# Graph attention on one core: leaky ReLU as one ScalarE pass, masking moved from TensorE to VectorE, engine loops unrolled

### Which function is being tuned?

```python
def _L0_gnn_ref(x, adj, h):
    return (1.0 - 0.1) * (adj @ x) + 0.1 * h

def _L1_gnn_ref(X, A, W, b, a_s, a_r):
    H = X @ W.T + b
    s = H @ a_s
    r = H @ a_r
    e = jax.nn.leaky_relu(A * s + A * r.T, negative_slope=0.2)
    masked = jnp.where(A > 0, e, -9000000000000000.0)
    att = jax.nn.softmax(masked, axis=1)
    return att @ H

x = _layernorm(x + _L0_gnn_ref(x, adj, L0_gnn_h), axis=-1)
x = _layernorm(x + _L1_gnn_ref(x, adj, L1_gnn_W, ...), axis=-1)
```

### Which lines change?

It does five things. `leak` and `leaky` become one ScalarE Prelu pass over each chunk, with the logits scaled by 1/MASKED_BY. Of the four chunks only chunk 0 (`MIXED`) keeps the mask matmul; chunks 1 to 3 (`PLAINS`) are masked by VectorE after `logits`, exponentiated in rows by ScalarE with a scale of -MASKED_BY, and then only transposed. Of the eight quotas of a tile VectorE copies the fourth out of PSUM (`copy_quota`) and ScalarE the other seven. The order of stages within a tile is new on ScalarE and VectorE. All loops, in both stages, become straight code.

```diff
+    MIXED = 0
+    PLAINS = range(1, CHUNKS)
+    DVE_QUOTA = 3
+    ACT_QUOTAS = QPT - 1
...
-        def leak(act, i, e, c):
+        def leaky(act, i, e, c):
             wait_apart(act, (p_turned, (i - 2) * QPT + (c + 1) * QPC))
-            act.activation(t[e][:, chunk(c)], r_wide[:, chunk(c)], ACT.Identity, scale=SLOPE,
-                           bias=leak_cols[:, bass.ds(i, 1)]).then_inc(leak_done, 1)
-        def leaky(dve, i, e, c):
-            dve.wait_ge(leak_done, i * CHUNKS + c + 1)
-            dve.scalar_tensor_tensor(out=t[e][:, chunk(c)], in0=r_wide[:, chunk(c)],
-                                     scalar=sr_cols[:, bass.ds(i, 1), 0], in1=t[e][:, chunk(c)],
-                                     op0=ALU.add, op1=ALU.max).then_inc(leaky_done, 1)
+            act.activation(t[e][:, chunk(c)], r_wide[:, chunk(c)], ACT.Prelu, scale=1.0 / MASKED_BY,
+                           bias=leak_cols[:, bass.ds(i, 1)], alpha=SLOPE).then_inc(leaky_done, 1)
...
-                with eng.Fori(0, GROUPS // 2 - 1) as u:
-                    group(2 * u + 1, 2 * u, 1)
-                    group(2 * u + 2, 2 * u + 1, 0)
-                group(GROUPS - 1, GROUPS - 2, 1)
+                for g in range(1, GROUPS):
+                    group(g, g - 1, g % 2)
...
-                with eng.Fori(0, (TILES - 4) // TURNS) as u:
-                    for k in range(TURNS):
-                        step(TURNS * u + 2 + k, k % 2)
-                for e in range(2):
-                    step(TILES - 2 + e, e)
+                for i in range(TILES):
+                    step(i, i % 2)
...
+                        if c == MIXED:
+                            sp.wait_ge(edges_done, i)
+                            sp.wait_ge(logits_done, (i - 1) * CHUNKS + c + 1)
                         else:
...
+                            sp.wait_ge(masked_done, (i - 1) * len(PLAINS) + c)
...
-                    if q // QPC == PLAIN:
+                    if q // QPC == MIXED:
+                        act.activation(pt[:, q % 2], quota_ps[:, q % 2], ACT.Exp, scale=MASKED_BY).then_inc(exp_done, 1)
...
+                def plain(i, e, c):
                     act.wait_ge(bias_done, i + 1)
...
+                    act.wait_ge(masked_done, i * len(PLAINS) + c)
+                    act.activation(t[e][:, chunk(c)], t[e][:, chunk(c)], ACT.Exp, scale=-MASKED_BY,
                                    bias=shift_bias[:, e:e + 1]).then_inc(plain_exp, 1)
...
+                    ahead = {3: 2, 5: 3}
+                    beyond = {6: 0, 7: 1}
+                    for q in range(QPT):
+                        if q != DVE_QUOTA:
                             probabilities(i, q)
...
+                        if q % QPC == QPC - 1 and q // QPC + 1 in PLAINS:
+                            plain(i, e, q // QPC + 1)
+                        if q in ahead and not is_last(i):
+                            leaky(act, i + 1, 1 - e, ahead[q])
+                        if q in beyond and not (isinstance(i, int) and i >= TILES - 2):
+                            leaky(act, i + 2, e, beyond[q])
...
+                def mask(i, e, c):
+                    wait_apart(dve, (logits_done, i * CHUNKS + c + 1))
+                    dve.scalar_tensor_tensor(out=t[e][:, chunk(c)], in0=chunk_slot[:, c], scalar=0.0,
+                                             in1=t[e][:, chunk(c)], op0=ALU.is_le, op1=ALU.subtract)\
+                        .then_inc(masked_done, 1)
...
+                def copy_quota(i):
+                    dve.wait_ge(p_turned, i * QPT + DVE_QUOTA + 1)
+                    dve.wait_ge(q_used, i * QPT + DVE_QUOTA - 1)
+                    dve.tensor_copy(pt[:, DVE_QUOTA % 2], quota_ps[:, DVE_QUOTA % 2]).then_inc(copied, 1)
...
+                        copy_quota(i)
+                        return
+                    logits(dve, n, o, 0)
+                    finish(denominators)
+                    edges(n, o)
+                    finish(residual)
+                    logits(dve, n, o, 1)
+                    finish(statistics)
+                    mask(n, o, 1)
+                    finish(moments)
+                    copy_quota(i)
+                    logits(dve, n, o, 2)
+                    mask(n, o, 2)
+                    logits(dve, n, o, 3)
+                    shifts(n, o)
+                    mask(n, o, 3)
...
+                    c = q // QPC
                     if q == 0:
+                        pe.wait_ge(edges_done, i + 1)
                         pe.wait_ge(shift_done, i + 1)
...
+                    elif q % QPC == 0:
+                        pe.wait_ge(plain_exp, i * len(PLAINS) + c)
                     for n in range(QB):
                         col = (q * QB + n) * P
                         to = quota_ps[:, q % 2, n * P:(n + 1) * P]
...
+                        if c != MIXED:
...
-                    pe.wait_ge(exp_done, i * QPT + q + 1)
+                    if q == DVE_QUOTA:
+                        pe.wait_ge(copied, i + 1)
+                    else:
+                        pe.wait_ge(exp_done, i * ACT_QUOTAS + q + (1 if q < DVE_QUOTA else 0))
```

More of the change, by code:

```diff
@@ L120, in gnn_kernel @@
         r_wide = sb("r_wide", [P, N])
-        one = sb("one", [P, 1])
         Haug = sb("Haug", [P, NB, HC])
@@ L171, in gnn_kernel @@
         leak_cols_done = sem("leak_cols_done")
-        leak_done = sem("leak_done")
         leaky_done = sem("leaky_done")
@@ L182, in wait_apart @@
         def wait_apart(eng, *waits):
[L185 to L192, removed]
+            for s, value in waits:
+                wait(eng, s, value)
         def chunk(c):
             return slice(c * CW, (c + 1) * CW)
-        def leak(act, i, e, c):
+        def leaky(act, i, e, c):
             wait_apart(act, (p_turned, (i - 2) * QPT + (c + 1) * QPC))
-            act.activation(t[e][:, chunk(c)], r_wide[:, chunk(c)], ACT.Identity, scale=SLOPE,
-                           bias=leak_cols[:, bass.ds(i, 1)]).then_inc(leak_done, 1)
-        def leaky(dve, i, e, c):
-            dve.wait_ge(leak_done, i * CHUNKS + c + 1)
-            dve.scalar_tensor_tensor(out=t[e][:, chunk(c)], in0=r_wide[:, chunk(c)],
-                                     scalar=sr_cols[:, bass.ds(i, 1), 0], in1=t[e][:, chunk(c)],
-                                     op0=ALU.add, op1=ALU.max).then_inc(leaky_done, 1)
+            act.activation(t[e][:, chunk(c)], r_wide[:, chunk(c)], ACT.Prelu, scale=1.0 / MASKED_BY,
+                           bias=leak_cols[:, bass.ds(i, 1)], alpha=SLOPE).then_inc(leaky_done, 1)
         def logits(dve, i, e, c):
@@ L214, in logits @@
             dve.tensor_tensor_reduce(out=t[e][:, chunk(c)], in0=chunk_slot[:, c], in1=t[e][:, chunk(c)],
-                                     scale=1.0, scalar=LEAST_SHIFT if c == 0 else high[:, e, c - 1:c],
+                                     scale=1.0, scalar=LEAST_SHIFT / MASKED_BY if c == 0 else high[:, e, c - 1:c],
                                      op0=ALU.mult, op1=ALU.max,
@@ L336, in _ @@
                                    base=0, pattern=[[-1, P]], channel_multiplier=1).then_inc(ident_done, 1)
-                pool.memset(one[:, :], 1.0)
                 pool.memset(power[:, :], -0.5).then_inc(ident_done, 1)
@@ L359, in _ @@
                 rows_in(0)
-                with pool.Fori(1, GROUPS) as g:
+                for g in range(1, GROUPS):
                     rows_in(g)
@@ L436, in _ @@
                 for c in range(EARLY):
-                    leak(act, 0, 0, c)
+                    leaky(act, 0, 0, c)
                 for stage in (norm, move_x1t, move_r):
@@ L535, in _ @@
                 dve.wait_ge(cols_done, GROUPS - 1)
-                dve.tensor_scalar(leak_cols[:, 0:NB - SUB], sr_cols[:, 0:NB - SUB, 0], SLOPE, None, ALU.mult)\
+                dve.tensor_scalar(leak_cols[:, 0:NB - SUB], sr_cols[:, 0:NB - SUB, 0], 1.0 / MASKED_BY, None, ALU.mult)\
                     .then_inc(leak_cols_done, 1)
@@ L539, in _ @@
                     stage(GROUPS - 1)
-                leaky(dve, 0, 0, 0)
                 logits(dve, 0, 0, 0)
-                leaky(dve, 0, 0, 1)
                 move_heads(GROUPS - 1)
@@ L545, in _ @@
                 dve.wait_ge(cols_done, GROUPS)
-                dve.tensor_scalar(leak_cols[:, NB - SUB:NB], sr_cols[:, NB - SUB:NB, 0], SLOPE, None, ALU.mult)
+                dve.tensor_scalar(leak_cols[:, NB - SUB:NB], sr_cols[:, NB - SUB:NB, 0], 1.0 / MASKED_BY, None, ALU.mult)
             @block.tensor
@@ L645, in gnn_kernel @@
         edges_done = sem("edges_done")
-        sign_done = sem("sign_done")
-        signed_done = sem("signed_done")
+        masked_done = sem("masked_done")
         shift_done = sem("shift_done")
@@ L651, in gnn_kernel @@
         plain_exp = sem("plain_exp")
-        plain_done = sem("plain_done")
+        copied = sem("copied")
         exp_done = sem("exp_done")
@@ L667, in gnn_kernel @@
             t.append(sb("t1", [P, N], F32, L1))
```

(86 more changed lines are left out.)

### What does the profiler show before the change?

One profiled execution on the slowest core, in us unless ns is written; L12 is line 12 of the kernel. 1 busy time (PEld: TensorE's weight loads), 2 busy tenths in 40 slices (PEclk: granted clock), 3 DMA queues, 4 the chain that ended last, 5 costly groups with the idle time before them and its releaser, 6 DMA issues.

```text
span 2934.8 us, 59319 instructions
## 1 busy us (share of the span) xinstructions
PE 2661.2 (91%) x21061; PEld 2411.9 (82%) x21061; DVE 2498.0 (85%) x3141; ACT 2019.8 (69%) x2115; POOL 568.1 (19%) x440
## 2 busy tenths in 40 slices
PE   6898989787989888869999999999999999999999
PEld 5677767676767666759999999999999999999998
DVE  6787878676878778789998999999999999999995
ACT  4555545454545545568888888888888888888885
POOL 0000000000000000013332233333223333322332
PEclk9999999899989999979999999999999999999999
DMA  9999999898999989944444444444444444444441
GB/s 242 234 245 227 240 209 249 202 226 204 252 227 232 236 198 240 239 164 179 179 173 165 157 163 176 178 172 171 176 161 161 170 179 178 172 170 165 167 165 72
DMA packets 367017, 566.14 MB, mean 193 GB/s; under 512 B 17424, under 2 KB 255120, under 8 KB 333968
## 3 DMA queue, kind: packets, MB, share of 16 engines
q1 hardware_dynamic: 358800, 541.19, 64.8%
q0 software_dynamic: 7936, 20.98, 2.2%
HBM read 553.72 MB, written 8.39 MB: 192 GB/s over the span
## 4 chain that ended last, share of the span: by engine, by line
PE 54%; issue 1%; ACT 0%; DVE 0%; POOL 0%; ACTq 0%; DVEq 0%; POOLq 0%
PE ps L921 32%; PE ps L911 12%; PE ps L912 6%; PE ps L909 4%; ACT pt L759 0%; DVE t L214 0%; DVE t L207 0%; DVE edge L806 0%; POOL o L743 0%; POOL out_x L746 0%; POOL rstd L740 0%; ACTq L180 0%; DVE y L836 0%; DVE st L841 0%; DVE shift L812 0%
## 5 line engine op out<-in xcount | busy, mean ns | idle before, releaser
L921 PE MATMUL ps<-Haug,pt 128*128 128x129 f32 x8192 | 1020.8, 277 | 23.3 <-ACT pt L759 23.3
L921 PEld LDWEIGHTS ps<-Haug,pt 128*128 128x128 f32 x8192 | 955.9, 191 | 30.9 <-ACT pt L759 26.4
L207 DVE SCALAR_TENSOR_TENSOR t<-r_wide,sr_cols,t 128x2048 f32<-128x2048 f32 x256 | 594.3, 2338 | 19.8 <-ACT t L201 10.0
L911 PE MATMUL ps<-ident,t 128*128 128x128 f32 x3072 | 569.0, 279 | 45.2 <-issue 31.4
L581 PE MATMUL ps<-ah,xh 128*128 128x512 f32 x1024 | 470.9, 460 | 93.3 <-DVE al L474 76.9
L388 ACT CAST ah<-ps 128x512 fp32r<-128x512 f32 x576 | 337.2, 586 | 313.6 <-PE ps L569 247.4
L912 PE MATMUL ps<-shift,edge 128*128 128x128 bf16 x3072 | 547.5, 220 | 0.0
L759 ACT ACTIVATE pt<-ps 128x1024 f32<-128x1024 f32 x384 | 393.7, 1025 | 187.4 <-PE ps L912 187.4
L201 ACT ACTIVATE t<-r_wide,leak_cols 128x2048 f32<-128x2048 f32 x256 | 512.4, 2003 | 1.1 <-PEq L221 1.1
L911 PEld LDWEIGHTS ps<-ident,t 128*128 128x128 f32 x3072 | 433.3, 141 | 81.2 <-issue 34.0
L214 DVE CUSTOM_DVE_ANT_0 t<-a_ring,t,high 128x2048 f32<-128x2048 f32 x192 | 450.1, 2344 | 11.1 <-DVE high L214 11.1
(11 more groups left out here) (73 smaller groups left out, 2402.5 us busy)
## 6 DMA issues: line engine op xcount, KB each, us to landing
a_ring<-in_adj SPq DMA_DIRECT2D x400, 1024.0 KB, 6.2
a_ring<-in_adj SPq DMA_DIRECT2D x448, 256.0 KB, 8.4
xg<-in_x POOLq DMA_DIRECT2D x16, 256.0 KB, 5.8
hg<-in_L_gnn_h POOLq DMA_DIRECT2D x16, 256.0 KB, 9.0
x_scratch<-x POOLq DMA_DIRECT2D x16, 256.0 KB, 8.1
x1r<-x_scratch POOLq DMA_DIRECT2D x64, 64.0 KB, 4.0
out_x<-o POOLq DMA_DIRECT2D x64, 64.0 KB, 3.8
Haug<-in_x SPq DMA_DIRECT2D x9, 256.0 KB, 6.6
```

What stands on the lines that cost most here:

```text
L207: dve.scalar_tensor_tensor(out=t[e][:, chunk(c)], in0=r_wide[:, chunk(c)], scalar=sr_cols[:, bass.ds(i, 1), 0], in1=t[e][:, chunk(c)], op0 ...
L911: pe.matmul(to, t[e][:, col:col + P], ident[:, :], is_transpose=True, start=True, stop=False)
L921: last = pe.matmul(ps[:, OUT + e, 0:HC], pt[:, q % 2, n * P:(n + 1) * P], Haug[:, blk, :], start=(blk == 0), stop=(blk == NB - 1))
```

### What were the times without the change?

| what | value |
|---|---|
| median of 3 executions | 2936.0 us (2930.57 to 2936.28) |
| span of the profiled execution | 2934.8 us |
| TensorE matmul busy, whole span | 2661.2 us (91%) |
| VectorE busy, whole span | 2498.0 us (85%) |
| ScalarE busy, whole span | 2019.8 us (69%) |
| DMA share and rate, 340 to 1340 us | 0.92, 221 GB/s |
| DMA share and rate, 1500 to 2000 us | 0.47, 172 GB/s |
| TensorE granted clock, 340 to 1340 us / 1500 to 2000 us | 0.93 / 1.00 |

### What happened to the run time?

About level: a run takes 0.43% more time than it did.

The changed kernel took 2949.82 us (median of 20 executions, 2927.93 to 2970.59) against 2936.75 us for the kernel before (20 executions): a ratio of 1.0043, 95% interval 1.0023 to 1.0063. It is a little slower. The profiled execution took 2941.58 us, with a span of 2939.9 us.

What follows compares the result with a forecast made beforehand. The prediction took TensorE to bound the attention and summed 2936 - 8 (attention) - 20 (first stage's loops) = 2908 us, range 2850 to 2965 us; faster by over 0.2% had 0.70.

Steps and rivals of the forecast that it cites:

- a term of nothing in its sum: First stage: beyond 20 us off for loop boundaries, the sum 2936 - 8 - 20 had no term for its loads.
- The attention: Over 64 tiles: a tile goes from 25.43 to 25.3 us, gaining only about 8 us.
- two waits of 1.4 us for row exponentials: TensorE idles at chunks 1 and 3 of each tile until ScalarE's row exponential is done, adding 2.9 us a tile.
- the forecast's way to a slower kernel: ScalarE late at chunk 2 too: third wait of 1.4 us, tile 26.7 us, about 2997 us; slower given 0.21.
- The gain in matmuls: Attention: four mixed quotas turned plain save 4 x 0.53 us, TensorE's tile going from 24.55 to 22.4 us.
- The first stage's loops: Loop boundaries cost VectorE 41.1 us of issue; half counted, as transfers go on through part of it: 20 us saved.

### Why was the prediction wrong?

The forecast was 2908 us, faster; the change measured slower, 2949.82 against 2936.75 us. The main cause is not in what the change does to the arithmetic. Dropping the unused 4-byte tile `one` moved the ring into which `adj` is loaded by 32 bytes, and the first stage, which waits for that data, became slower. With the tile put back and nothing else, the changed kernel runs at 0.9714 of the kernel before instead of 1.0043, 2870.21 against 2953.37 us on one chip. The placement costs 80 us between the medians as they stand (2949.82 and 2870.21 us, on two chips) and about 97 us by the two ratios, since the kernel before is 17 us slower on the second chip as well. With the ring alone shifted by 32 bytes, the kernel before went from 2953.37 to 3039.53 us, 86 us. The prediction listed what the change removes as matmuls, passes and loops, and took each load of the first stage to cost what it did, a term of nothing in its sum; that step failed.

How it works, as far as the runs show it: packets of 512 bytes take 51.8 ns in the changed kernel and 44.1 ns with the tile put back, packets of 2048 bytes 116 and 113 ns, and the rate in the first stage falls from 235 to 222 GB/s. TensorE's granted clock falls with it, from 0.97 to 0.94, and its waits for the ring grow, from 39.1 to 58.7 us (340 to 1200 us). The clock is not the main carrier: with the ring alone shifted it was 0.93 against 0.94 in the kernel before, while a group of the first stage took 8% longer (83.3 against 77.1 us). The Trainium skill, in "DMA: Bandwidth & Descriptors", section "How a descriptor splits into AXI transactions", says that a transfer is cut into transactions of 256 bytes in beats of 32 bytes, and that one which starts off a 256-byte boundary begins its first transaction at the boundary below, so that the bytes ahead of its start cost beats too. By this rule of the Trainium skill a 512-byte piece would take 23 beats instead of 16 in the changed kernel, whose ring starts 224 bytes past such a boundary (44% more), and 17 beats with the ring alone shifted, 32 bytes past one (6% more); both are estimates from that section. The traces agree that a start off the boundary costs, but not with these sizes: 51.8 and 51.1 against 44 ns, 18% and 16% more, nearly the same for both. The Trainium skill words its rule for what a transaction reads, and here the ring is written. Which boundary counts here no run tells, since both shifted rings start 32 bytes past a multiple of 64 and nothing else was tried.

The attention was forecast rightly, the mechanism included. A tile was to go from 25.43 us to 22.4 us of TensorE work plus two waits of 1.4 us for row exponentials, 25.3 us; it takes 25.20 us, with two waits of 1.19 us and a slower turn (1.09 instead of 0.87 us) behind each. ScalarE did not become late at the middle chunk, which was the forecast's way to a slower kernel. The gain in matmuls is given back: with the old attention and straight code in both stages the kernel took 2832.01 us, 38 us less than the changed kernel with its tile put back, which agrees with 64 x (25.20 - 24.55) = 42 us. So the new masking and its order are a loss beside the loops' removal, which is worth 60 us in the attention (2891.58 to 2832.01 us).

The first stage's loops were mis-sized. The forecast counted half of VectorE's 41.1 us of issue, 20 us, on the ground that transfers go on meanwhile. Straight code in the first stage alone gave 62 us (2953.37 to 2891.58 us). Transfers do go on in the six pauses, at 255 to 276 GB/s, but behind each of them they run at 88 to 98 GB/s for 7 to 9 us, with TensorE's granted clock at 0.50 to 0.52; from 340 to 1200 us on the whole they run at 226 GB/s. How much of the 62 us each of these makes stays open. The Trainium skill, in "Runtime: NRT & Kernel Launch", section "Instruction fetch mechanics", says that a taken branch whose target is not in the window already fetched waits for a DMA fetch. The trace agrees with that reading as far as it goes: idle time without a releaser stood at the loops' boundaries, 2.22 us at one in the attention and up to 7.2 us in the first stage, and vanished in straight code, and from 340 to 1200 us the instruction queues moved 89 packets with the loops and 58 with the first stage straight. That it was the fetch was not tested.

Set beside the forecast's terms, in us: the attention gave -22 (loops -60, new order +38) where -8 was forecast, the first stage's loops -62 where -20 was, and the placement +97 where nothing was. The sum is +13 of 2953.37, the measured 0.43%. It closes by construction and is no check, because the last term is worked out from the two ratios. That 2949.82 us still lies within the stated range of 2850 to 2965 us is luck: errors of opposite sign nearly cancel.

### What carries over to other kernels?

Removing a tile, however small, can move all that is placed behind it (here 4 bytes moved the ring by 32): after such a change compare the addresses of the buffers that transfers write to, and the median landing time of the same issue, before blaming the code. In a stage that waits for data, keep such buffers where small packets were fast, with a pad if need be. And price each part of a change by itself: here the two removals of loops were worth 121 us (2953.37 to 2832.01 us), and the rest of the change took all of it back.

### What did the runs show of the hardware that was not expected?

- 32 bytes of placement of a transfer's destination are worth 2.7% here (ratio 1.0266, 2953.37 to 3039.53 us), with 7 ns more on each 512-byte packet (44.0 to 51.1 ns); packets of 8192 bytes kept their median of 309 ns.
- The first stage's loops cost more than their idle time shows: 62 us in all (GpSimd's own loop of 15 iterations among them), of which VectorE's records show 41.1 us at six boundaries. Behind each boundary TensorE's granted clock stood at 0.50 to 0.52 and the transfers at 88 to 98 GB/s for 7 to 9 us.
- Prelu takes 2004 ns for 128 x 2048, as Identity does (2003 ns), and alternates with Exp and Copy without reloading: the changed kernel has one table load in all, of 1283 ns.
